# The running sum and the small key-step operands of a product-key attention kernel placed in a PSUM bank of VectorE's own

## What was changed

One PSUM bank, `psV`, is now VectorE's. It holds the running sum (`kv_sum`), the shifted and masked halves of the positions (`halves`), `coded`, and a copy of the constants 0 to 15. The last addition of a tile still writes `kvm` in SBUF. The similarities lose their bank: they are written into the one of the two score banks that is free in turn, and the waits around it follow.

```diff
@@ -110,7 +110,6 @@
         finp = sb("finp", [P, TOP], u32)
         finr = sb("finr", [P, PS, TOP], u32)
         hot = sb("hot", [P, PS, TOP, TOP])
-        coded = sb("coded", [P, PS, TOP])
         part = sb("part", [P, PS, TOP])
         rowf = sb("rowf", [P, TOP])
         rowi = sb("rowi", [P, 2, TOP], u32)
@@ -139,10 +138,15 @@
         psO = bank("psO")
         psQ = bank("psQ")
         psY = bank("psY")
-        psM = bank("psM")
+        psV = bank("psV")
         psG = [psO, psQ]
         ps_q, ps_k = psQ[:, 0:P], psQ[:, P:2 * P]
         ps_ot, ps_y = psY[:, 0:P], psY[:, P:2 * P]
+
+        kv_sum = psV[:, 0:KV]
+        halves = psV[:, KV:KV + PS * TOP].bitcast(u32).rearrange("p (s k) -> p s k", s=PS)
+        coded = psV[:, KV + PS * TOP:KV + 2 * PS * TOP].rearrange("p (s k) -> p s k", s=PS)
+        ranks_to_16 = psV[:, KV + 2 * PS * TOP:KV + 2 * PS * TOP + TOP]
 
 
         s_dve = sem("dve_step")
@@ -225,6 +229,16 @@
             return chunk_at[t % NT] + (t // NT) * NCH
 
 
+
+        assert (NCH + NT) % 2 == 0
+
+        def sims_bank(t):
+            return psS[(chunk_at[t] + t) % 2][:, 0:PS * NK]
+
+        def score_bank(t, c):
+            return psS[(chunk_at[t] + t + 1 + c) % 2]
+
+
         @block.sync
         def _(sp):
             full = NT - 1
@@ -308,7 +322,7 @@
             mm, tr = nc.tensor.matmul, nc.tensor.transpose
             pe.wait_ge(w_loaded, 48)
 
-            mm(psM[:, 0:2], WTs[:, :], asb[:, :], start=True, stop=True).then_inc(wa_ps, 1)
+            mm(psV[:, 0:2], WTs[:, :], asb[:, :], start=True, stop=True).then_inc(wa_ps, 1)
             pe.wait_ge(consts_ready, 1)
             pe.wait_ge(wa_ready, 1)
 
@@ -395,18 +409,18 @@
             norm2_pair(1, 1)
             pe.wait_ge(norm2T_ready, 4)
 
-            def find_sims(h, t):
-                mm(psM[:, 0:PS * NK], xT[:, t * P:(t + 1) * P],
+            def find_sims(h, t, place):
+                mm(place, xT[:, t * P:(t + 1) * P],
                    simw[:, bass.ds(h, 1), :, :].rearrange("p o s k -> p (o s k)"), start=True, stop=True)\
                     .then_inc(sims_ps, 1)
 
-            find_sims(0, 0)
+            find_sims(0, 0, psY[:, 0:PS * NK])
 
             pe.wait_ge(sims_ready, 1)
-            find_sims(0, 1)
+            find_sims(0, 1, psY[:, 0:PS * NK])
             graph_row(NT - 1, 1)
             pe.wait_ge(sims_ready, 2)
-            find_sims(0, 2)
+            find_sims(0, 2, psY[:, 0:PS * NK])
             pairs(pe, norm2_pair, FIRST // 2)
             pe.wait_ge(norm2T_ready, NT // 2 + 2)
 
@@ -443,7 +457,7 @@
                                      start=(j == 0), stop=(j == t % NT))
                         one.then_inc(pv_done, 1)
 
-                def score(t):
+                def score(t, beside):
 
                     pe.wait_ge(q_ready, h * NT + (t + 1))
                     pe.wait_ge(kv_ready, h * NT + (t + 3))
@@ -454,12 +468,16 @@
                         g = chunk0(t) + c
                         w = min(CH, (t + 1) * P - c * CH)
 
-                        pe.wait_ge(s_ready, h * NCH + (g + 1))
+                        if c == 1:
+                            if beside:
+                                pe.wait_ge(sims_ready, h * NT + (t + 4))
+                        else:
+                            pe.wait_ge(s_ready, h * NCH + (g + (2 if c == 0 else 1)))
                         diagonal = c == chunks_of[t] - 1
-                        one = mm(psS[g % 2][:, 0:w], qT[:, :], keyT[:, c * CH:c * CH + w],
+                        one = mm(score_bank(t, c)[:, 0:w], qT[:, :], keyT[:, c * CH:c * CH + w],
                                  start=True, stop=not diagonal)
                         if diagonal:
-                            one = mm(psS[g % 2][:, w - P:w], identb[:, :], future[:, :], start=False, stop=True)
+                            one = mm(score_bank(t, c)[:, w - P:w], identb[:, :], future[:, :], start=False, stop=True)
                         one.then_inc(s_ps, 1)
 
                 for t, there in steps_of(first, last):
@@ -467,8 +485,10 @@
                         project(t - 3)
                     if there(3):
 
+
                         pe.wait_ge(sims_ready, h * NT + (t + 3))
-                        find_sims(h + (t + 3) // NT, (t + 3) % NT)
+                        pe.wait_ge(s_ready, h * NCH + (chunk_at[t] + 1))
+                        find_sims(h + (t + 3) // NT, (t + 3) % NT, sims_bank(t))
                     if there(0):
                         if t == 0:
                             pe.wait_ge(wq_ready, h + 1)
@@ -476,7 +496,7 @@
                     if there(-2):
                         attend(t - 2)
                     if there(0):
-                        score(t)
+                        score(t, there(3))
                     if there(-2):
 
                         pe.wait_ge(o_ready, h * NT + (t - 1))
@@ -562,25 +582,24 @@
             norm2_pair(0, 0)
             norm2_pair(1, 1)
 
-            def sims_out(n, q):
+            def sims_out(n, q, place):
                 act.wait_ge(sims_ps, n + 1)
-                copy(sims[:, q, :, :], psM[:, 0:PS * NK].rearrange("p (s k) -> p s k", s=PS))\
-                    .then_inc(sims_ready, 1)
+                copy(sims[:, q, :, :], place.rearrange("p (s k) -> p s k", s=PS)).then_inc(sims_ready, 1)
 
             def weights(n, q):
                 act.wait_ge(fin_ready, n + 1)
                 nc.scalar.activation(fexp[:, q, :], fin[:, q, :], ACT.Exp, bias=fneg[:, q:q + 1],
                                      accum_out=fsum[:, q:q + 1]).then_inc(fexp_ready, 1)
 
-            sims_out(0, 0)
-            sims_out(1, 1)
+            sims_out(0, 0, psY[:, 0:PS * NK])
+            sims_out(1, 1, psY[:, 0:PS * NK])
             graph_chunks(NT - 1, 1, range(GC))
             weights(0, 0)
             weights(1, 1)
             elu_and_deviation(1, slice(FIRST, NT))
 
             act.wait_ge(top_done, 1)
-            sims_out(2, 0)
+            sims_out(2, 0, psY[:, 0:PS * NK])
             pairs(act, norm2_pair, FIRST // 2)
             act.wait_ge(wqo_loaded, 32)
 
@@ -602,7 +621,7 @@
                     if there(3):
 
                         act.wait_ge(top_done, h * NT + (t + 2))
-                        sims_out(h * NT + (t + 3), 1 - q)
+                        sims_out(h * NT + (t + 3), 1 - q, sims_bank(t))
                     if there(0):
                         act.wait_ge(q_ps, h * NT + (t + 1))
                         nc.scalar.activation(qT[:, :], ps_q, ACT.Copy, scale=SCALE).then_inc(q_ready, 1)
@@ -646,7 +665,7 @@
                             g = chunk0(t) + c
                             w = min(CH, (t + 1) * P - c * CH)
                             act.wait_ge(s_ps, h * NCH + (g + 1))
-                            copy(srow[:, c * CH:c * CH + w], psS[g % 2][:, 0:w]).then_inc(s_ready, 1)
+                            copy(srow[:, c * CH:c * CH + w], score_bank(t, c)[:, 0:w]).then_inc(s_ready, 1)
                     if there(-2):
                         act.wait_ge(ot_ps, h * NT + (t - 1))
                         copy(oT[:, :], ps_ot).then_inc(ot_ready, 1)
@@ -679,8 +698,8 @@
                 dve.sem_inc(room, 2)
             v.memset(xs[:, NT - 1, :], 0.0).then_inc(x_padded, 1)
             dve.wait_ge(wa_ps, 1)
-            v.tensor_scalar(Wsb[:, D:D + 1], psM[:, 0:1], ALPHA - 1.0, None, ALU.mult)
-            v.tensor_copy(wa2[:, :], psM[:, 1:2].to_broadcast([P, P])).then_inc(wa_ready, 1)
+            v.tensor_scalar(Wsb[:, D:D + 1], psV[:, 0:1], ALPHA - 1.0, None, ALU.mult)
+            v.tensor_copy(wa2[:, :], psV[:, 1:2].to_broadcast([P, P])).then_inc(wa_ready, 1)
             dve.wait_ge(x_loaded, 48)
 
             def stats(tiles, done):
@@ -826,8 +845,8 @@
                 f1 = step(v.max(fin[:, q, 0:8], flat))
                 mix(7)
                 need(i2)
-                v.scalar_tensor_tensor(coded[:, :, :], topi[:, :, :], 1.0 / CODE,
-                                       iota16[:, :].unsqueeze(1).to_broadcast([P, PS, TOP]),
+                v.scalar_tensor_tensor(coded, topi[:, :, :], 1.0 / CODE,
+                                       ranks_to_16.unsqueeze(1).to_broadcast([P, PS, TOP]),
                                        ALU.mult, ALU.add)
                 need(f1)
                 cut = step(v.match_replace(candr[:, :], fin[:, q, 0:8], flat, LOWEST))
@@ -841,14 +860,14 @@
                 mix(9)
 
                 need(p2)
-                v.tensor_scalar(finr[:, 0, :], finp[:, :], 4, None, ALU.logical_shift_right)
-                ranks = step(v.tensor_scalar(finr[:, 1, :], finp[:, :], TOP - 1, None, ALU.bitwise_and))
+                v.tensor_scalar(halves[:, 0, :], finp[:, :], 4, None, ALU.logical_shift_right)
+                ranks = step(v.tensor_scalar(halves[:, 1, :], finp[:, :], TOP - 1, None, ALU.bitwise_and))
                 mix(10)
                 need(ranks)
 
```

(15 more changed lines are left out.)

## What the kernel has to compute

```python
q = (x @ Wq_pk).reshape(b, n, P, HEADS, DIM_KEY).transpose(2, 0, 1, 3, 4)
sim = jnp.einsum('pbnhd,pkhd->pbnhk', q, pk_keys)
scores, idx = jax.lax.top_k(sim, PK_TOPK)            # 16 of 128, twice
...
score = (scores[0][..., :, None] + scores[1][..., None, :]).reshape(b, n, HEADS, PK_TOPK * PK_TOPK)
final_scores, pk_idx = jax.lax.top_k(score, FINAL_TOPK)
final_indices = jnp.take_along_axis(index, pk_idx, axis=-1)
final_scores = jax.nn.softmax(final_scores, axis=-1)
...
k = jnp.einsum('bnhk,bnhkd->bnhd', kv_scores, keys_table[ind])
v = jnp.einsum('bnhk,bnhkd->bnhd', kv_scores, values_table[ind])
sim = jnp.einsum('bihd,bjhd->bhij', q, k)
sim = jnp.where(causal, sim, neg)
attn = jax.nn.softmax(sim, axis=-1)
out = jnp.einsum('bhij,bjhd->bhid', attn, v)
```

## Baseline

| | before |
|---|---|
| median of the timed runs | 4783.19 us |
| profiled execution: its own time | 4773.91 us |
| profiled execution: span | 4772.0 us |
| TensorE (matmul) busy | 2808.4 us, 59% |
| VectorE busy | 3389.9 us, 71% |
| ScalarE busy | 1769.2 us, 37% |
| GpSimd busy | 3327.4 us, 70% |
| chain that ended last | GpSimd 66%, issue 22%, TensorE 6%, VectorE 3% |
| granted TensorE clock, mean | 0.792 |

### One profiled run, no edit

The page is one execution under the profiler, slowest core; times in us unless marked ns, Lnnn a source line. Parts: engine busy times, 40 slices in busy tenths (PEclk is TensorE's granted clock), DMA queues, the critical chain, the costliest instruction groups (busy, mean ns, idle before and its releaser), DMA issues.

```text
span 4772.0 us, 54680 instructions
## 1 busy us (share of the span) xinstructions
PE 2808.4 (59%) x14056; PEld 2105.6 (44%) x14056; DVE 3389.9 (71%) x12219; ACT 1769.2 (37%) x3962; POOL 3327.4 (70%) x3341
## 2 busy tenths in 40 slices
PE   5883466735576456744576356744567356754567
PEld 4772244523454244533455234533455234533455
DVE  5887667766777677766777667766777677766774
ACT  3562234522344234522344234522344224532344
POOL 0006777777777777777777777777777777777774
PEclk9996678966788578966889578966789578976789
DMA  4652333333333333333333333333333333333332
GB/s 118 154 132 75 101 102 101 102 101 99 101 102 102 102 101 102 102 102 100 102 101 103 101 102 101 103 102 100 102 100 102 100 101 101 103 102 103 106 103 67
DMA packets 172647, 489.83 MB, mean 103 GB/s; under 512 B 54797, under 2 KB 61579, under 8 KB 169003
## 3 DMA queue, kind: packets, MB, share of 16 engines
q0 software_dynamic: 159744, 436.42, 31.6%
q1 hardware_dynamic: 12586, 49.92, 4.1%
HBM read 484.42 MB, written 1.70 MB: 102 GB/s over the span
## 4 chain that ended last, share of the span: by engine, by line
POOL 66%; issue 22%; PE 6%; DVE 3%; ACT 1%; DMA 1%; POOLq 0%; SPq 0%; DVEq 0%; ACTq 0%
POOL gath L299 66%; PE psO L378 2%; PE psQ L378 2%; PE psT L365 1%; DVE kvm L923 1%; ACT prT L493 1%; DMA gath<-in_kv_table,rowi 1%; PE psO L442 0%; DVE rneg L945 0%; PE psS L340 0%; PE psS L459 0%; DVE hn L697 0%; ACT prow L539 0%; PE psT L322 0%; POOLq L187 0%
## 5 line engine op out<-in xcount | busy, mean ns | idle before, releaser
L299 POOL DMA_INDIRECT gath<-in_kv_table,rowi x3328 | 3325.8, 999 | 1395.6 <-issue 1005.4
L923 DVE SCALAR_TENSOR_TENSOR kvm<-gath,wmix,kvm 128x256 f32<-128x256 f32 x3120 | 1489.3, 477 | 768.6 <-DMA gath<-in_kv_table,rowi 751.1
L442 PE MATMUL psO<-val,prT 128*128 128x128 f32 x5616 | 1016.1, 342 | 1248.9 <-ACT prT L493 1248.8
L442 PEld LDWEIGHTS psO<-val,prT 128*128 128x128 f32 x5616 | 925.5, 251 | 1318.4 <-ACT prT L493 1318.1
L459 PE MATMUL psS<-keyT,qT 128*128 128x512 f32 (+3 forms) x1568 | 819.4, 672 | 133.5 <-ACT keyT L493 133.5
L493 ACT ACTIVATE prT<-psT 128x512 f32<-128x512 f32 (+3 forms) x966 | 502.5, 548 | 591.6 <-PE psT L425 473.2
L493 ACT ACTIVATE srow<-psS 128x512 f32<-128x512 f32 (+3 forms) x784 | 426.8, 552 | 530.7 <-PE psS L459 444.3
L459 PEld LDWEIGHTS psS<-keyT,qT 128*128 128x128 f32 x1568 | 298.5, 220 | 572.3 <-issue 264.6
L425 PE MATMUL psT<-ident,prow 128*128 128x128 f32 x2808 | 479.6, 306 | 0.0
L572 ACT ACTIVATE fexp<-fin,fneg 128x16 f32<-128x16 f32 x208 | 64.0, 307 | 1049.9 <-DVE fneg L838 1049.8
L945 DVE TENSOR_REDUCE rneg<-srow 128x1 f32<-128x128 f32 (+12 forms) x208 | 404.4, 1944 | 14.2 <-ACT srow L493 14.2
(11 more groups left out here) (125 smaller groups left out, 3511.7 us busy)
## 6 DMA issues: line engine op xcount, KB each, us to landing
gath<-in_kv_table,rowi POOLq DMA_INDIRECT x3328, 2.7
gath<-in_adj SPq DMA_DIRECT2D x26, 1455.6 KB, 8.6
gath<-in_adj SPq DMA_DIRECT2D x25, 207.9 KB, 9.5
out_x<-xs SPq DMA_DIRECT2D x25, 64.0 KB
wpk<-in_wqpkT SPq DMA_DIRECT2D x1, 512.0 KB, 5.1
kpk<-in_keysT SPq DMA_DIRECT2D x1, 512.0 KB, 6.9
Wqs<-in_Wq SPq DMA_DIRECT2D x1, 512.0 KB, 19.5
Wos<-in_Wo SPq DMA_DIRECT2D x1, 512.0 KB, 20.4
```

Source lines behind the costliest of these rows:

```text
L299: pool.indirect_dma_start(gath[:, q, k, :], None, kv_table, bass.IndirectOffsetOnAxis(ap=rowi[:, q, k:k + 1], axis=0))\
L442: one = mm(psO[:, 0:D], prT[:, g % 2, b * P:(b + 1) * P], val[:, j, :], start=(j == 0), stop=(j == t % NT))
L923: one = v.scalar_tensor_tensor(dst, gath[:, q, k, :], wmix[:, q, k:k + 1], dst, ALU.mult, ALU.add)
```

## Measured

The kernel now needs 3.6% less time.

The kernel takes 4609.41 us (median of 4 runs, 4608.19 to 4609.97) where the kernel before, run beside it, takes 4782.0 us (4 runs, 4779.19 to 4783.9). The ratio is 0.9639, 95% interval 0.9622 to 0.9656: 172.6 us less.

The account below looks back on a forecast made before the run. The prediction took GpSimd's string of gathers as the bound. From 4783 us it took 155 us of gathers' waiting, giving 4628 us; it predicted 4630 us, range 4602 to 4690.

Parts of the forecast that it names:

- the string of gathers: GpSimd in the attention: 999 ns a gather plus about 302 ns of issue, 1.30 us x 3328 = 4330 us, sets the time.
- VectorE's 71%: VectorE's busy share: it waits for gathered data, so its own speed is not what the change must be judged by.
- a way into SBUF: GpSimd's gathers: one begun after a two-SBUF-input addition waits until that ends, 1.13 us against 0.95 us.
- the waiting: Gathers held up by VectorE: 50 to 55 ns of the 999 ns mean, 165 to 180 us over 3328 gathers.
- nine tenths: Share of the gathers' waiting for VectorE that the change was to take off: 150 to 160 us.
- the 285 ns operation with two SBUF inputs: VectorE, once a tile: keeps two SBUF inputs, counted as small against 15 additions of 477 ns.
- The late tiles: Late tiles of a head, with long scores and attention, may not wholly follow a faster GpSimd: 10 to 40 us back.
- PSUM as an operand of VectorE: VectorE's operations: a PSUM operand seems to cost nothing, 276 ns for the addition with psY, 285 without.
- its way to a slower kernel: VectorE's PSUM additions take about 850 ns, its step passes GpSimd's 20.8 us: about 4850 us; slower by over 0.2%: 0.04.
- TensorE's new waits: TensorE's waits ask for evictions that ScalarE has done in order before; priced at nothing.

## Review

### Why the prediction was right

**The main cause.** The kernel is faster because GpSimd's gathers no longer wait for VectorE's instructions with two inputs in SBUF. 3328 gathers set the pace, and their mean went from 999 to 950 ns: 164.6 us in the profiled executions, whose spans differ by 164.7 us. With only the banks rearranged, and every operand still in SBUF, the kernel took what it took before (ratio 1.0003), with the running sum alone in PSUM it won 142.3 us, with the small operands of the key step alone 47.6 us.

**What bounds the kernel.** The prediction took the string of gathers, 1.30 us each with their issue, as the bound, and VectorE's 71% as off the path. Right: GpSimd's idle time is the same before and after (1395.6 and 1396.7 us), the span follows its busy time to 0.1 us, and VectorE's own busy time even rose by 12 us without any harm.

**The mechanism.** The prediction read from one gather of 1.13 us and one of 0.95 us that a gather waits for a way into SBUF that an addition with two SBUF inputs holds until it ends. Right, and the traces show it closer than that. Before the change, a gather that was held by an addition or by the subtraction into `hot` ended some 820 ns after that instruction's end: with 583 ns of the subtraction still to run it took 1402 ns, with 484 ns 1302, with 303 ns 1122, with 212 ns 1031. Where at most about 130 ns were left and no other such instruction followed at once, nothing was lost: that is when the gather first needs what VectorE holds. Writing `hot` to PSUM from two inputs in SBUF changed nothing (1.40 us for a gather with the same lead, ratio 0.9998), so it is the inputs. The Trainium skill says this in SBUF — State Buffer, section Who interferes with whom: an instruction of VectorE with two SBUF inputs contends with one of GpSimd that reads SBUF, since the second input comes through a read interface that both share. The traces agree, with 1149 ns on average for gathers that began under such an addition and 948 ns under one with its sum in PSUM; that the gather reads its row numbers at that moment fits, and no run here shows it by itself.

**The size.** The prediction bounded the waiting at 165 to 180 us and took nine tenths off. The trace before holds 177.5 us above 948 ns, and 8.4 us are left, so nearly all went, not nine tenths; this tenth, 17 us, is most of what lies between the forecast of 4630 us and the 4609.41 us measured. (The 169.1 us that went are more than the 164.6 us won, since the gathers that nothing held took 949 ns and not 946, by their medians; no run says why.) Five gathers over 1 us remain. Three of them, of 2.8, 2.7 and 2.0 us, begin under long SBUF instructions at the end of the graph layer that the change does not touch. What the prediction had kept, the 285 ns operation with two SBUF inputs and the short ones, held up one gather after the change, of 1.07 us.

**The late tiles.** As a risk outside its sum it named 10 to 40 us given back by tiles with long scores and attention that would not follow a faster GpSimd. Nothing came back. After the start of the heads no wait of GpSimd is longer than 0.3 us. VectorE did wait longer for ScalarE's copy of the values in the late tiles (35.2 us in all, 23.7 before), but GpSimd's gathers never stood still for it; the reserve that the two buffers give is the likely reason, which no run measured.

**PSUM as an operand of VectorE.** It priced this at nothing. Right for the additions, which took 477 ns before and 478 after, so that its way to a slower kernel, additions of about 850 ns, did not come about. It did not see the first product of each tile, with one SBUF input: 357 ns in SBUF, 487 ns into PSUM, 27 us more over the span. That lies off the path. Its rows before and after:

```profile
L920 DVE TENSOR_SCALAR kvm<-gath,wmix 128x256 f32<-128x256 f32 x208 | 74.2, 357 | 470.9 <-DMA gath<-in_kv_table,rowi 432.5
L944 DVE TENSOR_SCALAR psV<-gath,wmix 128x256 f32<-128x256 f32 x208 | 101.3, 487 | 385.9 <-DMA gath<-in_kv_table,rowi 336.1
```

**The waits.** TensorE's new waits around the shared score banks were priced at nothing. Right: with the banks rearranged and all operands of the sum and the key step left in SBUF the kernel took 4770.06 us, beside 4769.35 us for the kernel before.

### What to carry to other kernels

Where GpSimd's indirect DMAs set the pace, look at the spread of their durations, not at the mean: a floor that most hold (948 ns here) and a tail that begins under VectorE instructions mean that an engine with spare time is holding up the one without. The cure is then not a faster instruction but an input elsewhere; one of two inputs in PSUM is enough, the output can stay in SBUF, and moving the one instruction that is met most often (the 15 additions a tile) brings most of it. To price one holder, go by the instruction whose end lets the gather go, and not by the one that the gather began under; and don't add up the gains of two holders that stand right behind each other. And a chain of waits that begins to run through another engine is no new limit as long as the engine that sets the pace has no longer wait than before.

### What the runs showed of the hardware that was not expected

A gather that waits for an addition can be handed on to the instruction behind it. Before the change 60 gathers began under the addition right ahead of the subtraction into `hot`; they took 1.48 to 1.86 us (1670 ns on average), which is 813 to 829 ns from the end of the subtraction. With one input of the subtraction in PSUM no such gather took over 1.26 us, and with the sum in PSUM 61 of 69 took about 0.95 us. So the small operands alone gave 47.6 us where 30 had been expected, and the two parts alone, 142.3 and 47.6 us, come to more than the 172.6 us of both.

An instruction with one SBUF input can hold a gather too. The first product of a tile, SBUF to SBUF, takes 357 ns; three gathers of the kernel before began under it: with 241 ns of it left the gather took 1057 ns, with 161 ns left 976 ns, while the third, begun 86 ns after it, took 946 ns. With so few the rule for the moment stays open. A longer instruction of this kind, at the end of the graph layer, shows the hold more plainly: with 1.14 us of it left the gather took 1.95 us, here in the kernel after:

```profile
388.77 1.80 DVE L790 TENSOR_SCALAR wh2a<-keyT 128x2816 f32<-128x2816 f32 x1
389.43 1.95 POOL L313 DMA_INDIRECT gath<-in_kv_table,rowi  x1 [0.30 <-issue]
```

Into PSUM the first product of a tile takes 487 ns, and the eight gathers under it took 945 to 958 ns. A reduction with one SBUF input holds nothing: 350 gathers under the row maximum took 948 ns on average after the change. The Trainium skill has a rule for the difference of the two durations (VectorE: DVE Perf Modes, section Why PSUM operands drop a tier): a mode that fetches one tensor through both SBUF read ports is closed to an instruction with a PSUM operand. The trace agrees with 357 against 487 ns.

The moment counts as much as the instruction. Before the change, a gather that met an addition begun 341 ns earlier lost 16 ns, one that met it at 83 ns lost 264 ns, and one that met it at 50 ns lost nothing. Of 24 gathers begun 50 to 60 ns after an addition none took over 1 us, of 35 begun 80 to 90 ns after one 33 did: in the first case the gather seems to get in first. The line is not sharp: seven gathers begun 30 to 45 ns after an addition were held all the same, six of them under the addition right ahead of the subtraction, and why stays open. So the loss depends on how two engines are in step, and taking one holder away changes how often the other is met.
